# A two-layer transformer kernel on eight cores: the first layer's opening put in another order, and two late loads issued later

## Chip, cores and metric

The kernel runs as one program on the eight cores of one Trainium2 chip. Each core works on one batch entry and one half of the output columns; the cores do not talk to each other. The metric is the device time of the slowest core in microseconds (us), the median over runs.

## What is computed

Four residual blocks on `x` of shape (4, 512, 256), with a context of the same shape:

```
x = x + tanh(g_xattn[0]) * attention0(layernorm(x), ctx)   # 16 heads of 16, relative position bias
x = x + tanh(g_ffn[0])   * ffn0(layernorm(x))              # 1024 wide, sine transform, relu
x = x + tanh(g_xattn[1]) * attention1(layernorm(x), ctx)   # 16 heads, no bias, output product
x = x + tanh(g_ffn[1])   * experts1(layernorm(x))          # soft mixture of 16 experts x 16 slots
```

attention0, which the change touches, is

```
q = h @ Wq + bq;  k = ctx @ Wk + bk;  v = ctx @ Wv + bv     # split into 16 heads
scores = q k^T / 4 + bias[head, i - j];  out = softmax(scores) v
```

## The kernel before

The kernel is written straight onto the engines: each engine has its own hand-ordered list of instructions, semaphores carry the order between them, and every DMA but two is issued by SyncE (SP), in program order, on one hardware queue.

**Precision.** Queries and keys are split into three bf16 parts. The six useful products of parts are laid along the contraction, so that one head is a "stack" of 96 rows (`k.qs`, `k.ks`). Two more rows of the stack carry the negated row maximum, which comes in by a small DMA per pair of heads (`store_neg`, L531).

**Opening of layer 0 (PE L685 on, ACT L850 on, DVE L965 on).** While x is loaded and normalised, PE runs idle products (`first_fill`, `FIRST_FILL` = 20 of them, 512 columns each). Then it transposes the normalised x (`turned`), and ACT and DVE copy the result to `hT`. PE makes the "units": `pe_unit(KC)` is the query product for heads 0 to 7, `pe_unit(KC+1)` that for heads 8 to 15, `pe_unit(0)` and `pe_unit(1)` the same for the key. The query units read `hT`; the key units read `ctxT`, which needs no normalisation. ACT takes each unit out of its PSUM bank (`act_unit`, L177 and L178), and DVE (units KC and 0) or POOL (units KC+1 and 1) cuts it into its parts (`cut_unit`, L192 to L196).

**Two ways to a stack.** The first heads' stacks are made on chip by PE with selection matrices (`pe_spread`, L286) and copied by ACT (L297) and DVE (L302). The stacks of heads 8 to 15 go through DRAM: `store_parts(u)` writes the parts (L215), and `load_stacks(u, n)` reads them back as stacks (L227): n = 0 is two heads, 192 KB; n = 1 is the six others, heads 10 to 15, 576 KB. The change moves the two loads with n = 1.

**First maxima.** PE multiplies queries by keys of one head half by half (`first_maxima(step)`, L604; a head is two steps), DVE adds the bias and takes row maxima (L914), and after step 3 DVE negates the maxima of heads 0 and 1 (L928 to L933). PE turns the negation (`turn_neg`, L664), ACT copies it (`copy_neg`, L820) and SP stores it into the stacks.

**The loop over heads.** For head c, PE makes four score tiles (`scores(c, j)`, L621, L626 and L628), maxima for head c + 4, and the products with the values of six tiles before. `scores(d, 0)` of an even head waits for the `store_neg` DMA of its pair. SP's loop issues in this order for head c: the bias slab of head c + 6 (`load_slab`, L524, 320 + 160 KB, from c = 1 on), the broadcast of `vectors` at c = 2 (L586, 640 KB), weights of the next block from c = 3 on, and last, for even c, `store_neg` of the pair that starts at head c + 2. So the `store_neg` of heads 4 and 5, issued at c = 2, stands behind slabs 7 and 8 and the vectors in the queue.

Of the kernel before, what the change touches and what calls it, by code (L numbers as in the profile page):

```python
# [29 lines left out]
KC = D // P  # L30
# [22 lines left out]
TERMS = 6  # L53
# [31 lines left out]
NEAR = (8, 4)  # L85
FIRST_FILL = 20

# [45 lines left out]
class Projection:  # L133
# [95 lines left out]
    def pe_wait_stacks(self, pe, layer, d):  # L229
# [13 lines left out]
        elif c and n in (0, 2):  # L243
            for u in (c, KC + c):
                pe.wait_ge(self.stack_in[u][min(n, 1)], (layer + 1) * 16)

    SPREADS = ((0, QUERY, 0), (0, KEY, 0), (0, KEY, 1), (0, QUERY, 1), (0, KEY, 2), (0, QUERY, 2), (0, KEY, 3), (0, QUERY, 3),
               (1, QUERY, 0), (1, QUERY, 1))
    MADE_AT = {spread: 2 * n + 1 for n, spread in enumerate(SPREADS)}

    OUT_AT = {(0, QUERY, 0): (2, 0), (0, KEY, 0): (3, 1), (0, KEY, 1): (5, 1), (0, QUERY, 1): (7, 1), (0, KEY, 2): (9, 1),
              (0, QUERY, 2): (11, 1), (0, KEY, 3): (13, 1), (0, QUERY, 3): (15, 1), (1, QUERY, 0): (16, 2),
# [13 lines left out]
    def pool_selections(self, pool):  # L266

        pool.wait_ge(self.sel_done, 1)
        for w in (QUERY, KEY):
            for term, n in enumerate(ORDER[w]):  # L270
                pool.tensor_scalar(self.k.sel[w][:, :, n, :, :, term], self.k.ident[:, 0:64 * KC].rearrange("p (q m d) -> p q m d", m=2, d=DH), 1.0, 0.0,
                                   ALU.mult, ALU.add).then_inc(self.sel_done, 1)

    def pe_spread(self, pe, layer, w, p, banks):

        u = self.UNITS.index((w, 0))
        before = NEXT_SPREADS.index((w, p)) - 1 if layer == 0 and p else -1
        pe.wait_ge(self.sel_done, 1 + TERMS * (2 if w == KEY else 1))
        self.wait_high(pe, layer, u)
# [120 lines left out]
def attention_layer(k, a, layer):  # L400
# [74 lines left out]
    with ExitStack() as local:  # L475
# [12 lines left out]
        if biased:  # L488
# [15 lines left out]
                      **{(w, p): [b[:, :] for b in obank] for w in (KEY, QUERY) for p in range(1, 4)}}  # L504
        unit_bank = ({KC: sbank[1], 0: sbank[0], KC + 1: sbank[1], 1: sbank[0]} if biased else
                     {KC: sbank[0], KC + 1: sbank[1]})
# [10 lines left out]
        with nc.Block() as block:  # L517
            @block.sync
            def _(sp):
# [8 lines left out]
                def store_neg(p):  # L528

                    sp.wait_ge(neg_copied, pair0 + p + 1)  # L530
                    sp.dma_start(k.qs[KROWS:KALL, 2 * p:2 * p + 2, :], negT[:, p % 2, :]).then_inc(neg_in[p % 2], 16)  # L531
# [5 lines left out]
                def load_stacks(u, others):  # L537
                    pr.sp_stacks(sp, layer, u, others)

                if biased:  # L540
# [3 lines left out]
                    sp.dma_start(k.const[:, 0:C_EXT], a["const"][:, 0:C_EXT]).then_inc(ident_in, 16)  # L544
                    sp.dma_start(k.wt[0][:, QUERY], a["L0_w"][:, QUERY]).then_inc(w0_in[QUERY], 16)
                    sp.dma_start(k.ctxT[:, :, :], a["ctxT"]).then_inc(ctx_in, 16)
                    for n in (KEY, 2):
                        sp.dma_start(k.wt[0][:, n], a["L0_w"][:, n]).then_inc(w0_in[n], 16)
# [9 lines left out]
                    load_slab(NSLAB - 1)  # L558
                    for n in range(2):
                        for u in (KC + 1, 1):  # L560
                            load_stacks(u, n)
                else:
# [9 lines left out]
                for c in range(H):  # L572
# [17 lines left out]
                    if negates(c):  # L590
                        store_neg(c // 2 + 1)

            @block.tensor
            def _(pe):
# [101 lines left out]
                def spread(w, p):  # L696
                    pr.pe_spread(pe, layer, w, p, near_banks[w, p])
# [12 lines left out]
                for c in range(KC):  # L710
                    for t in range(NT):
                        last = pe.transpose(mbank[0][:, c, t * P:t * P + P], xn[:, t, c * P:c * P + P], k.ident)
                    last.then_inc(turned, 1)
                k.fill(pe, mbank[1][:, 1, :], 2 if biased else 3)
                pe.wait_ge(turn_taken, (layer + 1) * KC)
                if biased:
                    pe.wait_ge(w0_in[QUERY], 16)
                    pr.pe_unit(pe, layer, KC, unit_bank[KC][:, :], hT)
                    pe.wait_ge(ctx_in, 16)
                    pe.wait_ge(w0_in[KEY], 16)  # L720
                    pr.pe_unit(pe, layer, 0, unit_bank[0][:, :], k.ctxT)
                    pr.wait_high(pe, layer, KC)
                    pr.pe_unit(pe, layer, KC + 1, unit_bank[KC + 1][:, :], hT)
                    spread(QUERY, 0)
                    spread(KEY, 0)
                    pr.wait_high(pe, layer, KC + 1)
                    pe.wait_ge(w0_in[2], 16)
# [4 lines left out]
                    v_tile(1)  # L732
                    pr.wait_high(pe, layer, 0)
                    pr.pe_unit(pe, layer, 1, unit_bank[1][:, :], k.ctxT)
                    first_maxima(2, 3)
                    spread(KEY, 1)
# [62 lines left out]
            def _(act):  # L799
# [49 lines left out]
                if biased:  # L849
                    act.wait_ge(bias_scaled, 1)  # L850
                    for u in (KC, 0, KC + 1):
                        pr.act_unit(act, layer, u, unit_bank[u][:, :])
                    take_spread(QUERY, 0, (0, 1))
                    take_spread(KEY, 0, (0,))
                    k.warm(act, ACT.Exp)
# [40 lines left out]
            def _(dve):  # L896
# [103 lines left out]
                if not biased:  # L1000
# [6 lines left out]
                    dve.tensor_tensor(k.mup[:, 1], k.mu[:, :, :], k.mup[:, 0], ALU.subtract).then_inc(k.mu_step, 1)  # L1007
                pr.cut_unit(dve, layer, KC)
                if biased:
                    pr.cut_unit(dve, layer, 0)  # L1010
                first = KEY if biased else QUERY
                pr.dve_spread(dve, layer, first, 0, near_banks[first, 0], 1)
# [834 lines left out]
```

## Time and profile before

| | us |
|---|---|
| median of 3 runs (277.45 to 278.15) | 277.51 |
| the profiled execution, device time | 275.64 |
| its span, slowest core (core 7) | 273.8 |
| spans of the eight cores | 270.9 to 273.8 |
| PE busy in the span | 245.2 (90%) |
| DVE busy in the span | 211.8 (77%) |
| ACT busy in the span | 162.3 (59%) |

The span runs from the first to the last instruction of a core. The device time of the same execution is 1.84 us longer, and the median of the timed runs is another 1.87 us above that. Times in the rows are counted from the start of the core's span; where nothing else is said they are of core 7.

### The profile page before, as it was taken

The numbers are of one execution on the slowest core, as the hardware profiler recorded it, in microseconds if no ns is written. First come the engines' busy times: TensorE is split into PE (matmuls) and PEld (weight loads), VectorE is DVE, ScalarE is ACT, GpSimd is POOL, SyncE is SP. The second block draws the span as 40 slices with busy tenths as digits, with TensorE's granted clock in tenths as the row PEclk, the third lists the DMA queues.
The fourth block names the chain that finished last, engine by engine and source line by source line (L and its number), as shares of the span: only waits on it lengthen the run. The fifth ranks groups of instructions, "written<-read, shape, count | busy, mean of one in ns | idle before, by whom it ended". The sixth has DMA issues, their size and how long they took to land. (4 is left out here: it accounts for less than half of the span.)

```text
span 273.8 us, 5490 instructions; the slowest of 8 cores (270.9 to 273.8 us)
## 1 busy us (share of the span) xinstructions
PE 245.2 (90%) x2010; PEld 158.6 (58%) x2010; DVE 211.8 (77%) x441; ACT 162.3 (59%) x324; POOL 151.5 (55%) x196
## 2 busy tenths in 40 slices
PE   8599898999999999899899878689999986997894
PEld 3245554667566665567787423245666665644793
DVE  4458587767887999988975778999999999484613
ACT  3377585567665676457993642367777785337420
POOL 5656338466999779218865580267978863100000
PEclk9999999999999999999999999999999998899998
DMA  6779588884765220013300372530000000150001
GB/s 121 251 190 266 202 167 209 175 220 117 174 158 148 84 87 30 2 57 96 79 0 0 117 172 57 144 89 3 3 1 3 3 1 4 44 209 0 0 2 38
DMA packets 18805, 25.52 MB, mean 93 GB/s; under 512 B 2230, under 2 KB 13914, under 8 KB 18650
## 3 DMA queue, kind: packets, MB, share of 16 engines
q1 hardware_dynamic: 17722, 24.77, 34.4%
q10 hardware_dynamic: 1056, 0.39, 0.5%
q8 instruction: 16, 0.26, 0.4%
q14 instruction: 11, 0.09, 0.1%
HBM read 20.12 MB, written 4.98 MB: 92 GB/s over the span
## 5 line engine op out<-in xcount | busy, mean ns | idle before, releaser
L808 ACT ACTIVATE prob<-a_sb 128x512 f32<-128x512 f32 x128 | 74.3, 598 | 42.0 <-PE a_sb L628 24.0
L1118 POOL TENSOR_TENSOR remn<-prob 128x512 f16<-128x512 f32 x57 | 64.9, 1151 | 26.2 <-ACT prob L808 25.6
L914 DVE CUSTOM_DVE_ANT_0 a_mb<-a_mb,a_slabh 128x512 f32<-128x512 f32 x64 | 42.8, 713 | 16.8 <-issue 16.8
L940 DVE TENSOR_TENSOR remn<-prob 128x512 f16<-128x512 f32 x49 | 50.9, 1066 | 0.0
L621 PE MATMUL a_sb<-qs,ks 98*128 98x512 bf16 x128 | 48.5, 379 | 1.8 <-DMA qs<-a_negT 1.1
L604 PE MATMUL a_mb<-ks,qs 96*128 96x512 bf16 x128 | 37.8, 380 | 5.0 <-DVE a_mx L919 4.6
L919 DVE TENSOR_REDUCE a_mx<-a_mb 128x2 f32<-128x1024 f32 x32 | 37.5, 1208 | 1.9 <-PE a_mb L604 1.9
L656 PE MATMUL a_ob<-v,prob 128*128 128x49 bf16 x424 | 35.8, 186 | 3.2 <-DVE remn L940 3.0
L656 PEld LDWEIGHTS a_ob<-v,prob 128*128 128x128 bf16 x424 | 30.4, 98 | 11.0 <-DVE remn L940 5.4
L658 PE MATMUL a_ob<-v,remn 128*128 128x33 bf16 x424 | 34.7, 178 | 0.0
L626 PE MATMUL a_sb<-a_slabh,anti 128*128 128x256 f32 (+1 forms) x64 | 34.6, 540 | 0.0
L658 PEld LDWEIGHTS a_ob<-v,remn 128*128 128x128 f16 x424 | 26.7, 97 | 10.4 <-issue 0.7
L652 PEld LDWEIGHTS a_ob<-v,prob 128*128 128x128 f32 x176 | 23.0, 193 | 0.3
L628 PE MATMUL a_sb<-a_slabl,antih 128*128 128x256 f16 (+1 forms) x64 | 22.4, 350 | 0.0
L652 PE MATMUL a_ob<-v,prob 128*128 128x17 f32 x176 | 21.2, 253 | 0.0
L604 PEld LDWEIGHTS a_mb<-ks,qs 96*128 96x128 bf16 x128 | 11.3, 98 | 15.8 <-DVE a_mx L919 9.2
L621 PEld LDWEIGHTS a_sb<-qs,ks 98*128 98x128 bf16 x128 | 14.1, 110 | 5.2 <-issue 1.3
L192 POOL TENSOR_TENSOR prob<-prob,part 128x512 f32<-128x512 f32 x5 | 6.3, 1262 | 16.1 <-ACT prob L1230 11.0
L628 PEld LDWEIGHTS a_sb<-a_slabl,antih 128*128 128x128 f16 x64 | 6.1, 96 | 13.7 <-issue 11.4
L812 ACT ACTIVATE oraw<-a_ob 128x196 f32<-128x196 f32 x32 | 10.7, 334 | 5.2 <-PE a_ob L658 5.2
L626 PEld LDWEIGHTS a_sb<-a_slabh,anti 128*128 128x128 f32 x64 | 12.1, 190 | 0.7
L1188 PE MATMUL ff_hb<-ff_hTp,w1p 128*128 128x512 f32 x48 | 12.1, 398 | 0.3 <-ACT ff_hTp L1236 0.3
(247 smaller groups left out, 467.8 us busy)
## 6 DMA issues: line engine op xcount, KB each, us to landing
a_slabh<-bias_high SPq DMA_DIRECT2D x16, 320.0 KB, 4.8
a_slabl<-bias_low SPq DMA_DIRECT2D x16, 160.0 KB, 5.3
a_work<-in_L_ffn_W SPq DMA_DIRECT2D x8, 256.0 KB, 5.1
wt<-in_L_w SPq DMA_DIRECT2D x7, 256.0 KB, 5.9
key_stacks<-part SPq DMA_DIRECT2D x3, 384.0 KB, 3.0
qs<-query_stacks SPq DMA_DIRECT2D x2, 576.0 KB, 7.4
ks<-key_stacks SPq DMA_DIRECT2D x2, 576.0 KB, 7.9
qs<-in_L_ffn_w SPq DMA_DIRECT2D x1, 1024.0 KB
```

The source lines that it names most:

```text
L604: mm = pe.matmul(mbank[step % 2][:, m, :], k.qs[0:KROWS, d, t * P:t * P + P], k.ks[0:KROWS, d, :], start=True, stop=True)
L621: mm = pe.matmul(sbank[n % 2][:, :], k.ks[0:KALL, d, kt * P:kt * P + P], k.qs[0:KALL, d, :], start=True, stop=True)
L626: pe.matmul(sbank[n % 2][:, 0:cols], k.anti[:, :], slabh[:, d % NSLAB, x0:x0 + cols].bitcast(F32R), start=False, stop=True, skip_group_che ...
L628: mm = pe.matmul(sbank[n % 2][:, 0:cols], k.antih[:, :], slabl[:, d % NSLAB, x0:x0 + cols], start=False, stop=True, skip_group_check=True)
L652: mm = pe.matmul(obank[buf][:, qt * 64:qt * 64 + 1 + DH], prob[:, buf, kt, qt * P:qt * P + P], k.v32[:, WHOLE[layer].index(kt), d, :], sta ...
L656: pe.matmul(obank[buf][:, qt * 64:qt * 64 + VW], hi(buf, kt, qt), k.v[:, kt, d, :], start=kt == 0 and qt == 0, stop=False, skip_group_chec ...
L658: mm = pe.matmul(obank[buf][:, qt * 64:qt * 64 + VLO], remn[:, buf, kt, qt * P:qt * P + P], k.v[:, kt, d, 0:VLO], start=False, stop=kt == ...
L808: act.activation(prob[:, d % 2, kt, :], sbank[n % 2][:, :], ACT.Exp).then_inc(exp_done, 1)
L914: ins = dve.tensor_tensor_reduce(out=mbank[step % 2][:, m, :], in0=mbank[step % 2][:, m, :], in1=back, scale=1.0, scalar=LOWEST, op0=ALU.a ...
L919: dve.tensor_reduce(mx[:, p % 2, d % 2, 2 * g:2 * g + 2], mbank[step % 2][:, :, :], AX.X, ALU.max)\
L940: dve.tensor_tensor(remn[:, d % 2, kt, :], prob[:, d % 2, kt, :], high[:, d % 2, kt, 1::2], ALU.subtract).then_inc(lo_dve, 1)
L1118: pool.tensor_tensor(remn[:, c % 2, kt, :], prob[:, c % 2, kt, :], high[:, c % 2, kt, 1::2], ALU.subtract).then_inc(lo_pool, 1)
```

## The change

- Idle products before the first transposes: 32 instead of 20. The two idle products behind the transposes go.
- The key unit for heads 0 to 7 is made first, directly behind the transposes; then the query unit for heads 0 to 7 and the query unit for heads 8 to 15. ACT, DVE, the selections on POOL and the first two spreads follow the same order (key first). The PSUM banks of the units change with it.
- `first_maxima(2)` is made ahead of the key unit for heads 8 to 15 instead of behind it.
- SP loads ctxT and the key weights ahead of the query weights.
- The two `load_stacks(u, 1)` (576 KB each) move from SP's list ahead of the loop to the end of head 0's part of it, behind `store_neg(1)`.

```diff
-FIRST_FILL = 20
+FIRST_FILL = 32
...
-        for w in (QUERY, KEY):
+        for w in (KEY, QUERY):
             for term, n in enumerate(ORDER[w]):
...
-                    sp.dma_start(k.wt[0][:, QUERY], a["L0_w"][:, QUERY]).then_inc(w0_in[QUERY], 16)
                     sp.dma_start(k.ctxT[:, :, :], a["ctxT"]).then_inc(ctx_in, 16)
-                    for n in (KEY, 2):
+                    for n in (KEY, QUERY, 2):
                         sp.dma_start(k.wt[0][:, n], a["L0_w"][:, n]).then_inc(w0_in[n], 16)
...
                     load_slab(NSLAB - 1)
-                    for n in range(2):
-                        for u in (KC + 1, 1):
-                            load_stacks(u, n)
+                    for u in (KC + 1, 1):
+                        load_stacks(u, 0)
...
                     if negates(c):
                         store_neg(c // 2 + 1)
+                    if biased and c == 0:
+                        for u in (KC + 1, 1):
+                            load_stacks(u, 1)
...
-                k.fill(pe, mbank[1][:, 1, :], 2 if biased else 3)
+                if biased:
+                    pe.wait_ge(ctx_in, 16)
+                    pe.wait_ge(w0_in[KEY], 16)
+                    pr.pe_unit(pe, layer, 0, unit_bank[0][:, :], k.ctxT)
+                else:
+                    k.fill(pe, mbank[1][:, 1, :], 3)
                 pe.wait_ge(turn_taken, (layer + 1) * KC)
                 if biased:
                     pe.wait_ge(w0_in[QUERY], 16)
                     pr.pe_unit(pe, layer, KC, unit_bank[KC][:, :], hT)
-                    pe.wait_ge(ctx_in, 16)
-                    pe.wait_ge(w0_in[KEY], 16)
-                    pr.pe_unit(pe, layer, 0, unit_bank[0][:, :], k.ctxT)
+                    pr.wait_high(pe, layer, 0)
+                    pr.pe_unit(pe, layer, KC + 1, unit_bank[KC + 1][:, :], hT)
+                    spread(KEY, 0)
+                    spread(QUERY, 0)
                     pr.wait_high(pe, layer, KC)
-                    pr.pe_unit(pe, layer, KC + 1, unit_bank[KC + 1][:, :], hT)
-                    spread(QUERY, 0)
-                    spread(KEY, 0)
-                    pr.wait_high(pe, layer, KC + 1)
                     pe.wait_ge(w0_in[2], 16)
                     v_tile(0)
                     first_maxima(0)
                     pr.wait_spread_out(pe, layer, KEY, 0)
                     first_maxima(1)
                     v_tile(1)
-                    pr.wait_high(pe, layer, 0)
+                    first_maxima(2)
+                    pr.wait_high(pe, layer, KC + 1)
                     pr.pe_unit(pe, layer, 1, unit_bank[1][:, :], k.ctxT)
-                    first_maxima(2, 3)
+                    first_maxima(3)
...
-                    for u in (KC, 0, KC + 1):
+                    for u in (0, KC, KC + 1):
                         pr.act_unit(act, layer, u, unit_bank[u][:, :])
+                    take_spread(KEY, 0, (0,))
                     take_spread(QUERY, 0, (0, 1))
-                    take_spread(KEY, 0, (0,))
...
-                pr.cut_unit(dve, layer, KC)
                 if biased:
                     pr.cut_unit(dve, layer, 0)
+                pr.cut_unit(dve, layer, KC)
```

## Rows read from the trace of the kernel before

**Rows 1.** Timeline of PE, opening: start, us, line, tile, count [idle before, releaser].
```profile
0.99 6.89 PE L1710 MATMUL a_mb<-ones 128*128 128x512 bf16 x20 [0.99 <-POOL ones L1068]
10.45 1.07 PE L712 MATMUL a_mb<-const,a_work 128*128 128x128 f32 x8 [2.57 <-ACT a_work L838]
11.35 0.59 PE L1702 MATMUL a_mb<-identb 128*128 128x512 bf16 x2
12.30 1.99 PE L168 MATMUL a_sb<-a_work,wt 128*128 128x512 f32 x4 [0.35 <-DVE a_work L999]
...
15.84 1.88 PE L168 MATMUL a_sb<-a_work,wt 128*128 128x512 f32 x4
17.55 2.92 PE L286 MATMUL a_mb<-part,sel 128*96 128x512 bf16 x12
```

**Rows 2.** Landing of the key weights, issued at 3.53: size, us to landing.
```profile
wt<-in_L_w SPq DMA_DIRECT2D x1, 256.0 KB, 7.7
```

**Rows 3.** Timeline of ACT, opening.
```profile
14.39 0.69 ACT L177 ACTIVATE prob<-a_sb,const 128x512 f32<-128x512 f32 x1 [2.67 <-PE a_sb L168]
...
27.93 1.24 ACT L297 ACTIVATE qs<-a_ob 96x512 bf16<-96x512 f32 x2 [0.35 <-PE a_ob L286]
```

**Rows 4.** Timeline of DVE: maxima step 2, first negation, step 14.
```profile
25.26 0.69 DVE L914 CUSTOM_DVE_ANT_0 a_mb<-a_mb,a_slabh 128x512 f32<-128x512 f32 x1 [0.74 <-issue]
...
28.00 0.17 DVE L928 TENSOR_SCALAR a_negf<-a_mx 128x8 f32<-128x8 f32 x1
...
52.27 0.69 DVE L914 CUSTOM_DVE_ANT_0 a_mb<-a_mb,a_slabh 128x512 f32<-128x512 f32 x1 [0.58 <-issue]
```

**Rows 5.** Timeline of PE: first negation turned, first score tile, head 4's first.
```profile
29.64 0.22 PE L664 MATMUL a_sb<-identb,a_neg 128*16 128x128 bf16 x1 [1.10 <-DVE a_neg L933]
...
33.78 0.38 PE L621 MATMUL a_sb<-qs,ks 98*128 98x512 bf16 x1
...
56.09 0.38 PE L621 MATMUL a_sb<-qs,ks 98*128 98x512 bf16 x1
```

**Rows 6.** Timeline of SP's DMA issues.
```profile
36.63 1.90 SPq L227 DMA_DIRECT2D ks<-key_stacks  x1
...
44.84 0.53 SPq L524 DMA_DIRECT2D a_slabh<-bias_high  x1
...
47.67 0.58 SPq L586 DMA_DIRECT2D vectors<-in_vectors  x1
52.90 0.67 SPq L531 DMA_DIRECT2D qs<-a_negT  x1
```

**Rows 7.** Landings of issues at 35.77 (near key), 36.63, 45.41, 47.67.
```profile
ks<-key_stacks SPq DMA_DIRECT2D x1, 192.0 KB, 5.9
...
ks<-key_stacks SPq DMA_DIRECT2D x1, 576.0 KB, 10.1
...
a_slabl<-bias_low SPq DMA_DIRECT2D x1, 160.0 KB, 3.2
...
vectors<-in_vectors SPq DMA_DIRECT2D x1, 640.0 KB, 8.1
```

**Rows 8.** Stretches of 2 us; the last two columns are DMA share and GB/s.
```profile
32.00:34.00 2.00, 2.00 (x11) 1.10 (x9) 1.41 (x6) 2.00 (x5) 0.72 (x2) 1.00 1.01 339
...
48.00:50.00 2.00, 2.00 (x15) 1.47 (x15) 1.54 (x5) 0.80 (x3) 0.97 (x2) 1.00 0.84 24
```

**Rows 9.** Timelines of SP and PE, layer 1: a negation's store and its tile.
```profile
170.43 0.69 SPq L531 DMA_DIRECT2D qs<-a_negT  x1
...
172.36 0.38 PE L621 MATMUL a_sb<-qs,ks 98*128 98x512 bf16 x1 [0.86 <-DMA qs<-a_negT]
```

**Rows 10.** Core 1: timeline of PE; a stretch (granted clock third from last).
```profile
10.68 1.27 PE L712 MATMUL a_mb<-const,a_work 128*128 128x128 f32 x8 [3.45 <-ACT a_work L838]
...
12.74 3.00 PE L168 MATMUL a_sb<-a_work,wt 128*128 128x512 f32 x4
...
12.50:14.00 1.50, 1.50 (x3) 0.74 (x3) 0.19 (x1) 0.00 (x0) 1.50 (x5) 0.50 0.09 24
```

More of the change, by code:

```diff
@@ L245, in pe_wait_stacks @@
                 pe.wait_ge(self.stack_in[u][min(n, 1)], (layer + 1) * 16)
-    SPREADS = ((0, QUERY, 0), (0, KEY, 0), (0, KEY, 1), (0, QUERY, 1), (0, KEY, 2), (0, QUERY, 2), (0, KEY, 3), (0, QUERY, 3),
+    SPREADS = ((0, KEY, 0), (0, QUERY, 0), (0, KEY, 1), (0, QUERY, 1), (0, KEY, 2), (0, QUERY, 2), (0, KEY, 3), (0, QUERY, 3),
                (1, QUERY, 0), (1, QUERY, 1))
     MADE_AT = {spread: 2 * n + 1 for n, spread in enumerate(SPREADS)}
-    OUT_AT = {(0, QUERY, 0): (2, 0), (0, KEY, 0): (3, 1), (0, KEY, 1): (5, 1), (0, QUERY, 1): (7, 1), (0, KEY, 2): (9, 1),
+    OUT_AT = {(0, KEY, 0): (1, 1), (0, QUERY, 0): (3, 0), (0, KEY, 1): (5, 1), (0, QUERY, 1): (7, 1), (0, KEY, 2): (9, 1),
               (0, QUERY, 2): (11, 1), (0, KEY, 3): (13, 1), (0, QUERY, 3): (15, 1), (1, QUERY, 0): (16, 2),
@@ L277, in pe_spread @@
         before = NEXT_SPREADS.index((w, p)) - 1 if layer == 0 and p else -1
-        pe.wait_ge(self.sel_done, 1 + TERMS * (2 if w == KEY else 1))
+        pe.wait_ge(self.sel_done, 1 + TERMS * (1 if w == KEY else 2))
         self.wait_high(pe, layer, u)
@@ L504, in attention_layer @@
                       **{(w, p): [b[:, :] for b in obank] for w in (KEY, QUERY) for p in range(1, 4)}}
-        unit_bank = ({KC: sbank[1], 0: sbank[0], KC + 1: sbank[1], 1: sbank[0]} if biased else
+        unit_bank = ({0: sbank[0], KC: sbank[1], KC + 1: sbank[0], 1: sbank[0]} if biased else
                      {KC: sbank[0], KC + 1: sbank[1]})
```

## The prediction, on record before the changed kernel was run

> **What bounds the kernel now.** I read the page first: the slowest core spans 273.8 us and PE is busy for 90% of it, so the question is when PE can start and where it waits. Then I read PE's timeline of the first 60 us. In the opening PE is held by a chain: x is loaded and normalised, the transposes start at 10.45, the query unit at 12.30 behind DVE's copy of the transposes, the spreads at 17.55 [rows 1]. At 29.64 PE has waited 1.10 us for DVE's negation; the first score tile is at 33.78 [rows 5]. From there PE runs nearly without a gap through sixteen heads, so a microsecond won before 33.78 is worth a microsecond at the end, and a wait put into PE's loop costs its full length. Last I read SP's issues and their landings, since one edit moves 1,152 KB within SP's queue [rows 6, 7].
>
> **The opening, step by step (core 7).** The transposes issue until 11.35, where the two idle products stand now [rows 1]. The key unit needs ctxT and the key weights. The weights are the later of the two: issued at 3.53, they land 7.7 us later, at 11.2 [rows 2]; with the query weights' 256 KB out of the way both should be there by about 10.5. So the key unit starts at 11.37. Units follow each other at 1.71 us (15.84 to 17.55 [rows 1]): the query unit at 13.1, after the copy of the transposes which is done by 12.3, the second query unit at 14.8, the spreads at 16.5 instead of 17.55: 1.0 us won. Dropping the two idle products is in this sum, as the key unit takes their place. ACT starts its first unit 2.09 us after PE does (14.39 against 12.30 [rows 1, 3]), so at 13.4, and is done with three at 18.0. DVE cuts the key from 14.7 to 16.5 and the query to 18.4; the second spread's third product waits for that by about 0.1 us. The selections on POOL are made before the spreads begin, in either order, and are covered. The semaphore values and the banks that change with the order add no wait: the second query unit's bank is free at 14.7, when ACT has taken the key unit.
>
> The maxima: steps 0 and 1 reach DVE at 20.85, and a step takes 1.27 us. Today DVE then idles 0.74 us and starts step 2 at 25.26, because PE makes the key unit for heads 8 to 15 first [rows 4]. With `first_maxima(2)` ahead of that unit, step 2 runs at 23.4, and step 3, made behind the unit at 24.8, runs from 25.0 to 26.3. The negation starts at 26.4 instead of 28.00 [rows 4] and is done by 27.3 to 27.9. ACT is next in line: it leaves the key unit at about 25.85, and the two spreads behind it let PE go at 28.0. So the turn of the negation moves from 29.64 to about 28.0, and PE's work from there to the first score tile, 4.14 us without a gap [rows 5], moves with it: first tile at 32.1 instead of 33.78. **I take a lead of 1.7 us.** From below: if everything hung on ACT's takes of the spreads, which end at 28.65 instead of 29.17 (27.93 + 1.24 [rows 3]), it would be 0.5; from above 1.9.
>
> **More idle products.** Twenty end at 7.88 [rows 1]. Two take 0.59 us and one 0.38 [rows 1, 5], so they are 0.21 apart and twelve more end at 10.4 to 10.5. On core 7 that just reaches the transposes (10.45) and costs nothing. On a core whose x comes early it can cost up to a microsecond, but such a core has this much in hand on the slowest. On core 1 PE idled 3.45 us ahead of the transposes; its granted clock then read 0.50, that is 1.2 instead of 2.4 GHz, and the first unit took 3.00 us instead of 1.99 [rows 1, 10]. The longer filling closes that gap: a gain of about 1.0 us on a core that falls in it. Core 7 did not, so this is nothing in the sum, and I take 0.2 for it in going to the median.
>
> **The late loads.** Today the two loads of 576 KB are issued ahead of the loop, the second at 36.63 [rows 6], and they land by 46.7 (10.1 us after issue [rows 7]), in a time when nothing else is wanted. Behind `store_neg(1)` they take exactly the place in the queue that slab 7 has now (44.84 [rows 6]), and slabs 7 and 8 and the vectors stand behind them. What this adds: the last near load lands at 41.7 (35.77 + 5.9) and the late ones at 46.7 [rows 7], so 5.0 us for 1,152 KB. The bounds are 3.5 us, at the 339 GB/s of the best stretch [rows 8], and 5.8. Against it, the queue moves almost nothing from 48 to 50 (24 GB/s at a share of 0.84 [rows 8]), a hole that a fuller queue may partly fill: 0 to 1.8 us back, I take 0.9. So what stands behind lands about 4.1 us later in the shifted clock.
>
> Who waits for it? Slab 7 lands at 48.6 (45.41 + 3.2 [rows 7]) and DVE wants it at 52.27 [rows 4], 3.7 us in hand; slab 8 has about as much. DVE is then late by half a microsecond, in a loop in which it idles longer than that (0.58 before this step alone [rows 4]), and this costs nothing. If the whole 5.8 came on top, DVE would be 2.1 late and might hold PE by some of it, in place of part of the wait that follows. But `store_neg` of heads 4 and 5 is issued at 52.90 behind the vectors [rows 6], and `scores(4, 0)` at 56.09 [rows 5] waits for it. On an empty queue a negation's store takes 1.93 us from issue to the tile that waits for it (170.43 to 172.36 [rows 9]), so here it could be there at 54.83: 1.26 us in hand. The vectors land at 55.77 (47.67 + 8.1 [rows 6, 7]), so this store comes through just as the queue runs dry. If it has to stay behind the vectors, I take it to be ready 0.4 us ahead of their landing: 55.4 + 4.1 = 59.5, against 56.09. **PE waits 3.4 us**, and behind it in PE's list stands the whole loop. Bounds: 3.5 - 1.8 - 0.7 = 1.0 us, and 5.8 - 0.7 = 5.1 us. Net 3.4 - 1.7 = 1.7 us slower.
>
> That transfers keep their order is read from the landings: the near key load, 192 KB, needs 5.9 us behind a full queue [rows 7]. The Trainium skill says on this ("DMA: Bandwidth & Descriptors", Queues, rings and completion order) that each DMA engine consumes descriptors in ring order, and that one copy may use fewer than all the engines. By that the negation's store is held as long as its own engines are behind, which supports the forecast's sign and leaves its size open.
>
> **Sum.** The profiled execution has 275.64 around its span of 273.8. With the change: 275.64 - 1.7 + 3.4 = 277.3. The median before is 1.87 above the profiled execution; I carry this over and take off 0.2 for the idle products: 277.5 + 1.7 - 0.2 = **279.0 us**.
>
> **Rivals.**
> 1. *The negation's store is not held*: its few packets pass. Then the lead stays: 277.5 - 1.7 = 275.8, and with the clock won on a bad core 274.8. For it: no store of the first layer is late today. Against it: the one in question meets a queue that has just run dry, so that proves little. It decides as soon as the time added behind the loads is under 2.3 us. Chance 0.3.
> 2. *Lead and wait cancel*: the loads take 3.5 to 4.3 us and the hole is filled, which gives a wait of 1.0 to 2.4 and 276.8 to 278.3. Chance 0.2.
> 3. *The wait also costs the clock.* PE idles over 3 us in the loop; core 1 lost 1.0 us on one unit after 3.45 us idle [rows 10]. The time would be 280.2. The Trainium skill ("TensorE: Matmul & The Clock Gate", Why this matters for your kernels) warns of idle gaps between bursts of matmuls for that reason, and core 1 agrees. Chance 0.1.
> 4. The forecast, 278.3 to 279.9: chance 0.4.
> 5. The change might not do what it says: if the key weights landed after 12.3, the front would be no earlier. Their row puts them a microsecond before that even now; this is inside the lead's bound of 0.5.
>
> So faster 0.3, within 0.3% (0.83 us, about what a measurement of this kernel can tell from no change) 0.2, slower 0.5. The range, 275.2 to 280.4, reaches from rival 1 to rival 3; the likeliest case alone has 278.3 to 279.9.
>
> **What would show it.** Right: the key unit at about 11.4, the first negation turned at 28.0, the first score tile near 32.1; then the late loads issued at about 43, the vectors landing near 58 and the first tile of head 4 with 2 to 4 us of idle time ahead of it, released by the negation's store. Wrong: that tile at 54.4 with no idle time; a first score tile later than 33; or PE waiting for DVE, because slab 7 is late.

## The result: slower by 4.6 us, and the profile after

The changed kernel takes **282.05 us** (median of 4 runs, 281.62 to 283.37), against 277.48 for the kernel before (median of 4, 275.72 to 278.15). The ratio is 1.0191, with a 95% interval of 1.0145 to 1.0237. The forecast was 279.0, with a range up to 280.4: the sign and the place of the loss were right, and the size was not. The ratios leave out executions in which the cores of a die ran at a lower clock than the rest, and executions more than 1.5% above their kernel's fastest; where the second rule drops some that only the kernel's own waits lengthened, the mean with them is given too.

The page of the changed kernel's profiled execution (282.18 us, span 280.4, slowest core again core 7): the granted clock in 40 slices, and the group of the first product of a score tile, with its busy time, mean and idle time ahead of it.

```profile
span 280.4 us, 5510 instructions; the slowest of 8 cores (272.1 to 280.4 us)
PE   8999999859999999899899888768999988998894
PEclk9999999957999999999999999999999997899998
L622 PE MATMUL a_sb<-qs,ks 98*128 98x512 bf16 x128 | 50.4, 394 | 5.8 <-DMA qs<-a_negT 5.1
```

Two things are new. In the eighth and ninth slices (49 to 63 us) PE is busy for less of the time, and in the ninth and tenth (56 to 70 us) the granted clock is 0.5 and 0.7. And one group of matmuls waited 5.1 us for the negation's store, `qs<-a_negT`.

PE's timeline on core 7, opening and then the first tiles of heads 0, 2 and 4:

```profile
10.43 1.07 PE L713 MATMUL a_mb<-const,a_work 128*128 128x128 f32 x8 [0.18 <-ACT a_work L842]
11.33 1.88 PE L168 MATMUL a_sb<-ctxT,wt 128*128 128x512 f32 x4
16.49 1.89 PE L286 MATMUL a_mb<-part,sel 128*96 128x512 bf16 x8
...
28.31 0.22 PE L665 MATMUL a_sb<-identb,a_neg 128*16 128x128 bf16 x1
...
32.45 0.38 PE L622 MATMUL a_sb<-qs,ks 98*128 98x512 bf16 x1
...
45.14 0.38 PE L622 MATMUL a_sb<-qs,ks 98*128 98x512 bf16 x1
...
59.13 0.61 PE L622 MATMUL a_sb<-qs,ks 98*128 98x512 bf16 x1 [4.25 <-DMA qs<-a_negT]
```

The first negation is turned at 28.31, where it was 29.64, and the first score tile is at 32.45, where it was 33.78 [rows 5]: a lead of 1.33 us. Head 4's first tile is at 59.13 instead of 56.09 [rows 5], with 4.25 us of idle time ahead of it, released by the store. Its first product takes 0.61 us where the others take 0.38: the clock has already fallen.

SP's issues on core 7, and the landings of the two late loads, the second halves of slabs 7 and 8 and the vectors (KB each, us from issue to landing), which answer to [rows 6, 7]:

```profile
42.76 0.68 SPq L531 DMA_DIRECT2D qs<-a_negT  x1
43.48 0.46 SPq L227 DMA_DIRECT2D qs<-query_stacks  x1
43.98 0.50 SPq L227 DMA_DIRECT2D ks<-key_stacks  x1
...
45.11 1.37 SPq L524 DMA_DIRECT2D a_slabl<-bias_low  x1
...
47.39 0.82 SPq L524 DMA_DIRECT2D a_slabl<-bias_low  x1
48.25 0.78 SPq L584 DMA_DIRECT2D vectors<-in_vectors  x1
51.54 0.68 SPq L531 DMA_DIRECT2D qs<-a_negT  x1
...
69.91 0.68 SPq L531 DMA_DIRECT2D qs<-a_negT  x1
```

```profile
qs<-query_stacks SPq DMA_DIRECT2D x1, 576.0 KB, 6.8
ks<-key_stacks SPq DMA_DIRECT2D x1, 576.0 KB, 8.9
...
a_slabl<-bias_low SPq DMA_DIRECT2D x1, 160.0 KB, 8.9
...
a_slabl<-bias_low SPq DMA_DIRECT2D x1, 160.0 KB, 9.4
...
vectors<-in_vectors SPq DMA_DIRECT2D x1, 640.0 KB, 11.2
```

The vectors land at 48.25 + 11.2 = 59.45; before it was 55.77, and with the lead it would have been about 54.4. So with the lead taken out the vectors land 5.0 us later. The store issued at 51.54 lets PE go at 59.13, 0.3 us ahead of the vectors' landing and 7.6 us after its issue.

Slab 7, which stands right behind the late loads, lands at 45.11 + 8.9 = 54.0, where it was 48.6 [rows 6, 7]: with the lead of 1.36 us that core 7 then has, that is 6.8 us later. Slab 8 lands at 47.39 + 9.4 = 56.8; before, it was issued at 47.04 and landed at 53.1, which makes 5.0. Its landing before:

```profile
a_slabl<-bias_low SPq DMA_DIRECT2D x1, 160.0 KB, 6.1
```

DVE needs slab 7 for its next maxima. The products that it reduces there were made by PE at 50.27, and the slab had just landed when it went on at 54.10, so it is the slab that it waited for, and not the PE group that the row names:

```profile
54.10 0.06 DVE L912 MEMSET a_tick<- 128x1 f32 x1 [3.77 <-PE a_mb L605]
```

Stretches of core 7. The columns are the stretch, its length, busy time of PE, PEld, DVE, ACT and POOL, then granted clock, DMA share and GB/s:

```profile
48.00:50.00 2.00, 2.00 (x25) 1.20 (x24) 1.25 (x5) 0.95 (x3) 1.86 (x2) 1.00 0.97 207
...
56.00:58.00 2.00, 0.00 (x0) 0.00 (x0) 1.42 (x6) 0.00 (x0) 0.39 (x2) 0.66 1.06 276
58.00:60.00 2.00, 0.87 (x4) 0.50 (x5) 0.00 (x0) 0.00 (x0) 0.20 (x1) 0.50 0.91 262
60.00:62.00 2.00, 2.00 (x14) 1.04 (x13) 0.91 (x4) 0.60 (x1) 0.00 (x0) 0.50 0.94 349
62.00:64.00 2.00, 2.00 (x12) 2.00 (x11) 1.04 (x3) 0.60 (x1) 0.81 (x1) 0.50 0.15 57
64.00:66.00 2.00, 2.00 (x7) 0.65 (x7) 0.00 (x0) 0.66 (x2) 0.24 (x1) 0.50 0.00 0
66.00:68.00 2.00, 2.00 (x24) 1.23 (x23) 1.40 (x5) 0.70 (x3) 1.04 (x1) 0.78 0.04 8
68.00:70.00 2.00, 2.00 (x22) 1.49 (x20) 1.49 (x6) 2.00 (x7) 0.00 (x0) 1.00 0.00 0
```

From 58 to 66 the granted clock is 0.50, that is 1.2 instead of 2.4 GHz, and from 60 on PE, busy all the time, issues 7 to 14 instructions in two microseconds where it issues 22 to 24 afterwards. The hole at 48 to 50 is indeed filled: 207 GB/s, where it had 24 [rows 8].

**The sum on core 7.** Take three points in time, and the kernel before at each: head 2's first tile 46.50 (now 45.14), head 4's first tile 56.09 (now 59.13), and the issue of the store for heads 6 and 7, 63.28 (now 69.91). Up to the first the change wins 1.36. From the first to the second it loses 13.99 - 9.59 = 4.40, which is the wait (the row of the tile has 4.25). From the second to the third it loses 10.78 - 7.19 = 3.59, in which nothing waits: that is the clock. -1.36 + 4.40 + 3.59 = 6.6 us, and the spans differ by 280.4 - 273.8 = 6.6. Nothing else in the profile moves the end.

The same reading for all eight cores of that execution, ordered by the wait; "distance" is from head 4's first tile to the issue of the store for heads 6 and 7, which is 7.19 us on core 7 before:

| core | wait, us | distance, us | above 7.17 | span, us |
|---|---|---|---|---|
| 0 | 1.41 | 7.17 | 0 | 272.1 |
| 6 | 2.71 | 8.68 | 1.51 | 274.4 |
| 4 | 2.92 | 8.75 | 1.58 | 275.1 |
| 2 | 3.09 | 10.35 | 3.18 | 278.9 |
| 3 | 3.15 | 10.25 | 3.08 | 277.6 |
| 5 | 3.69 | 11.09 | 3.92 | 279.7 |
| 1 | 4.12 | 8.76 | 1.59 | 276.7 |
| 7 | 4.25 | 10.78 | 3.61 | 280.4 |

Every core waits, and the seven that wait longest pay a second time, 1.5 to 3.9 us, after the wait is over. Core 0 waits 1.41 us, pays nothing afterwards and ends first. On none of the eight does PE stand idle for more than 0.25 us between the two points of "distance".

### The profile page after: what moved, and what is told of

Read it like the earlier page. It is cut to its first block and busy times, and to the rows that moved or that the text cites. A ratio compares the mean times of both kernels' runs of the same rounds, so it can differ in the third digit from the quotient of the medians.

```text
span 280.4 us, 5510 instructions; the slowest of 8 cores (272.1 to 280.4 us)
## 1 busy us (share of the span) xinstructions
PE 251.6 (90%) x2020; PEld 161.6 (58%) x2020; DVE 212.1 (76%) x441; ACT 162.1 (58%) x324; POOL 152.1 (54%) x196
## 5 line engine op out<-in xcount | busy, mean ns | idle before, releaser
L622 PE MATMUL a_sb<-qs,ks 98*128 98x512 bf16 x128 | 50.4, 394 | 5.8 <-DMA qs<-a_negT 5.1
L944 DVE TENSOR_TENSOR remn<-prob 128x512 f16<-128x512 f32 x49 | 50.2, 1051 | 0.0
L605 PE MATMUL a_mb<-ks,qs 96*128 96x512 bf16 x128 | 38.9, 388 | 5.3 <-DVE a_mx L923 4.6
L657 PE MATMUL a_ob<-v,prob 128*128 128x49 bf16 x424 | 36.4, 188 | 2.7 <-DVE remn L944 2.5
L627 PE MATMUL a_sb<-a_slabh,anti 128*128 128x256 f32 (+1 forms) x64 | 35.9, 561 | 0.0
L659 PEld LDWEIGHTS a_ob<-v,remn 128*128 128x128 f16 x424 | 27.4, 98 | 11.6 <-issue 2.6
L653 PEld LDWEIGHTS a_ob<-v,prob 128*128 128x128 f32 x176 | 23.9, 199 | 0.3
L629 PE MATMUL a_sb<-a_slabl,antih 128*128 128x256 f16 (+1 forms) x64 | 23.0, 359 | 0.0
L653 PE MATMUL a_ob<-v,prob 128*128 128x17 f32 x176 | 21.9, 258 | 0.0
```

Of the source, the lines that this page charges most:

```text
L605: mm = pe.matmul(mbank[step % 2][:, m, :], k.qs[0:KROWS, d, t * P:t * P + P], k.ks[0:KROWS, d, :], start=True, stop=True)
L622: mm = pe.matmul(sbank[n % 2][:, :], k.ks[0:KALL, d, kt * P:kt * P + P], k.qs[0:KALL, d, :], start=True, stop=True)
L627: pe.matmul(sbank[n % 2][:, 0:cols], k.anti[:, :], slabh[:, d % NSLAB, x0:x0 + cols].bitcast(F32R), start=False, stop=True, skip_group_che ...
L629: mm = pe.matmul(sbank[n % 2][:, 0:cols], k.antih[:, :], slabl[:, d % NSLAB, x0:x0 + cols], start=False, stop=True, skip_group_check=True)
L653: mm = pe.matmul(obank[buf][:, qt * 64:qt * 64 + 1 + DH], prob[:, buf, kt, qt * P:qt * P + P], k.v32[:, WHOLE[layer].index(kt), d, :], sta ...
L657: pe.matmul(obank[buf][:, qt * 64:qt * 64 + VW], hi(buf, kt, qt), k.v[:, kt, d, :], start=kt == 0 and qt == 0, stop=False, skip_group_chec ...
```

## Experiments

Theory A: the late loads, put ahead of slab 7, hold up the store of heads 4 and 5; PE's wait costs its length, and the clock that falls during it costs as much again; the new opening alone wins. Rival theories are named with the runs. Ratios are to the kernel before, run beside each group on the same chip; its medians were 277.36, 278.09 and 276.09 us for the three groups. Waits are those of the eight cores of the profiled execution.

### Splitting the change in two

**New opening, late loads where they were before** (the edit is against the changed kernel, as in every experiment that does not say "the kernel before"):

```
                     load_slab(NSLAB - 1)
-                    for u in (KC + 1, 1):
-                        load_stacks(u, 0)
+                    for n in range(2):
+                        for u in (KC + 1, 1):
+                            load_stacks(u, n)
...
                         store_neg(c // 2 + 1)
-                    if biased and c == 0:
-                        for u in (KC + 1, 1):
-                            load_stacks(u, 1)
```

> The whole opening of the changed kernel, but the two late loads where the kernel before has them, ahead of the loop. If the late loads' place is the whole loss (they hold the store of heads 4 and 5's negation, and the idle wait brings PE's clock down), this is faster than before by the lead the trace of the changed kernel shows at its first score tile, 1.3 us: about 276.2 us, with head 4's first tile near 54.8 on the slowest core and no wait ahead of it. If instead the store of heads 2 and 3's negation is now held by the late loads, up to 0.9 us of the lead is lost again at head 2's first tile. If the opening itself were the loss, it would stay near 282.

Measured: ratio **0.992 [0.9884, 0.9955]**, profiled execution 273.91 us, spans 269.5 to 272.1. No core waits ahead of head 4. This is the best kernel of the study. It doesn't keep the whole lead everywhere: on cores 4 and 7 the store of heads 2 and 3 now meets the late loads in the queue, and PE waits 0.75 and 0.56 us at head 2. Core 7:

```profile
46.23 0.39 PE L620 MATMUL a_sb<-qs,ks 98*128 98x512 bf16 x1 [0.56 <-DMA qs<-a_negT]
```

**The kernel before with the loads moved** (the same two edits the other way round, on the kernel before):

> The kernel before with the late loads alone moved behind head 0's store. If the place in the queue is the cause: a wait of about 4 us ahead of head 4's first tile, half clock for 3 to 10 us behind it, and a time of 277.5 + 4 + 2 to 4 = 283.5 to 285.5 us. If the wait came from the opening being earlier, it would be small here and the time near 277.5.

Measured: ratio **1.0266 [1.0178, 1.0353]**; waits 4.34, 2.54, none, 3.37, 3.91, 2.65, 1.80, 4.43. The clock fell behind the four longest (spans 280.9 to 283.6) and not behind 2.65, 2.54 and 1.80 (272.8 to 275.7). Its core 7, PE's tile and a stretch behind it:

```profile
61.15 0.61 PE L623 MATMUL a_sb<-qs,ks 98*128 98x512 bf16 x1 [4.43 <-DMA qs<-a_negT]
```

```profile
62.00:64.00 2.00, 2.00 (x14) 1.03 (x13) 0.89 (x4) 0.60 (x1) 0.25 (x2) 0.50 0.87 266
```

So the parts add up within their intervals: -0.8% for the opening and +2.7% for the loads, against +1.9% for both; that they meet to the decimal is luck, as both together, measured again below, gave +2.6%. The wait and the half clock belong to the loads alone.

**The kernel before with 32 idle products** (`FIRST_FILL = 32`, nothing else):

> The kernel before with 32 idle products in the opening instead of 20, nothing else. Theory A (they only close the gap ahead of the transposes on cores whose x comes late): no half clock in the opening on any core, the slowest core unchanged within 0.5 us, 276.8 to 277.6 us, ratio 0.997 to 1.000. Theory B (they hold up the transposes on early cores): slower by up to 1 us, ratio 1.002 to 1.004. The lead of the opening (1.5 us for everything together) would then be the new order alone.

Measured: ratio **1.000 [0.9977, 1.0023]**. On cores whose x comes late the filling now reaches the transposes, as on its core 1, where PE had idled 3.45 us before [rows 10]:

```profile
0.99 9.92 PE L1710 MATMUL a_mb<-ones 128*128 128x512 bf16 x32 [0.99 <-POOL ones L1068]
10.75 1.04 PE L712 MATMUL a_mb<-const,a_work 128*128 128x128 f32 x8
```

The filling by itself neither wins nor costs anything measurable on the slowest core. So the win of the opening is its order, of products and of loads. On that core 1 the filling did pay: from the transposes to the first score tile it took 23.3 us (10.75 to 34.04), before 24.55 (10.68 to 35.23).

**The new opening with 20 idle products** (the first kernel of this section with `FIRST_FILL = 20`):

> The opening alone, as in the run before, but with 20 idle products instead of 32. If the idle products matter only on cores that fall to half clock in the opening (two of eight in the profile before, 1.0 us each), the two kernels differ by 0 to 1 us: 276.0 to 277.0 us. If the front key product and the order make the whole gain, it is as fast as with 32, 276.0.

Inconclusive as a time: one execution of eight is left, and there is no ratio. Its profile still shows where the short filling matters. On core 3 the clock falls in the opening:

```profile
11.01 1.06 PE L711 MATMUL a_mb<-const,a_work 128*128 128x128 f32 x8 [3.37 <-ACT a_work L840]
```

```profile
11.00:14.00 3.00, 3.00 (x11) 1.77 (x12) 0.69 (x1) 0.60 (x1) 2.99 (x8) 0.70 0.53 157
```

From the start of the transposes to the first score tile core 3 takes 23.3 us (11.01 to 34.28) and core 7, with 3.93 us idle and the same fall, 23.4; cores 0, 1 and 2 take 22.0 with 1.93 to 2.93 us idle and no fall, as core 7 of the changed kernel does with 32 (10.43 to 32.45). So the longer filling is worth some 1.3 us on a core where the clock would fall, and nothing on those three.

### Where the loads can go

**Behind the store of heads 4 and 5** (`c == 0` becomes `c == 2` in the moved lines):

> The changed kernel with the late loads two heads later, behind the store of heads 4 and 5's negation instead of behind that of heads 2 and 3. The queue theory says that both stores now meet a queue without them, so no wait at head 2 or head 4; slab 9 and the store of heads 6 and 7 stand behind 1,152 KB, which need 5 us, and that store is issued 10 us later. Expected: 276.1 us. If any place in the loop costs, because the transfers slow the loop down while they run, it would be near 282.

Measured: ratio **1.0076 [1.0028, 1.0123]**, slower than the 276.1 us expected, because the wait moves on to the next store, at head 6's first tile: 1.79, 2.70, 2.13, 2.16, 1.73, 0.50, 0.42, 1.20. (At head 4 three cores still wait 0.20 to 0.58.) The half clock follows it on the first five cores and on none of the other three; the spans of the five are 274.2 to 278.1 against 270.7 to 271.9. Core 3:

```profile
66.32 0.39 PE L622 MATMUL a_sb<-qs,ks 98*128 98x512 bf16 x1 [2.16 <-DMA qs<-a_negT]
```

```profile
68.00:70.00 2.00, 2.00 (x10) 1.59 (x9) 1.84 (x6) 0.60 (x1) 1.76 (x4) 0.50 0.96 318
```

**Half of the move**: only the late key load, 576 KB, is issued behind `store_neg(1)`; the late query load stays ahead of the loop.

> The changed kernel, but only one of the two late loads (576 KB of keys) moved behind head 0's store, the other where the kernel before has it. If the wait is the time that the moved bytes add ahead of the store, less the 1.2 us that were in hand, half the bytes leave 5.0/2 = 2.5 us added instead of 5.0: a wait of 1.5 to 2 us, the clock falling on some of the cores, and 278 to 280 us. If the wait is a matter of the second load alone, it is the same as with both.

Measured: ratio **0.9954 [0.9911, 0.9996]** over five executions. A sixth, at 279.58 with one core at 277.8, is left out of it; with it the mean is 276.4 us against 277.2 for the kernel before, no longer clear of noise. Waits: 0.35, none, none, 1.64, 1.64, 1.07, 0.24, 0.89. Half the bytes leave five cores of eight under 0.9 us; the cover is about that large. On cores 3 and 4 the clock falls (spans 275.7, 275.3), on core 5 with 1.07 us it doesn't (271.4). Core 3, then core 5:

```profile
56.91 0.39 PE L622 MATMUL a_sb<-qs,ks 98*128 98x512 bf16 x1 [1.64 <-DMA qs<-a_negT]
```

```profile
60.00:62.00 2.00, 2.00 (x8) 1.14 (x8) 0.00 (x0) 0.00 (x0) 0.98 (x1) 0.50 0.18 67
```

```profile
56.03 0.39 PE L622 MATMUL a_sb<-qs,ks 98*128 98x512 bf16 x1 [1.07 <-DMA qs<-a_negT]
```

```profile
58.00:60.00 2.00, 2.00 (x21) 1.39 (x21) 1.26 (x5) 1.12 (x3) 1.35 (x1) 1.00 0.73 216
```

**Vectors behind the store of heads 4 and 5**, so that 640 KB less stand ahead of it:

```
-                        if c == 2:
-                            sp.dma_start(k.vectors[...], a["vectors"]...)
                     if negates(c):
                         store_neg(c // 2 + 1)
+                    if biased and c == 2:
+                        sp.dma_start(k.vectors[...], a["vectors"]...)
```

> The changed kernel with the 640 KB broadcast of the vectors issued behind the store of heads 4 and 5's negation instead of ahead of it; the late loads stay behind head 0's store. If the store waits for whatever bulk was issued ahead of it, it loses the vectors' 3 us of the 4.2 us and a wait of about 1 us is left: 277 to 278 us. If the late loads hold it by themselves, the wait and the time (282) stay.

Measured: ratio **1.0143 [1.008, 1.0207]**, from three executions, in one of which (281.83) four cores had a mean clock of 0.91 to 0.92; the other two took 280.03 and 280.59, above the 277 to 278 expected. The waits shrink to none, 1.13, none, 2.17, 1.89, none, none, 2.06, and the clock falls behind 2.06 on core 7 alone (span 278.8, the others 270.8 to 276.0), not behind 2.17 and 1.89. So bytes issued ahead of the store lengthen PE's wait, as expected; but one core is enough to set the time. And now slab 7 shows: on cores 1 and 7 PE waits another 0.95 and 0.80 us for DVE, right behind the store's wait. Core 7:

```profile
59.17 1.01 PE L605 MATMUL a_mb<-ks,qs 96*128 96x512 bf16 x2 [0.80 <-DVE a_mx L918]
```

**Both query loads, near and late, brought forward**, with the new opening and the key loads ahead of the loop too:

```
                     store_neg(0)
+                    for n in range(2):
+                        load_stacks(KC + 1, n)
                     store_parts(1)
                     load_slab(NSLAB - 1)
                     for n in range(2):
-                        for u in (KC + 1, 1):
-                            load_stacks(u, n)
+                        load_stacks(1, n)
```

> New opening with both late loads ahead of the loop as before, but both query loads (192 and 576 KB) moved ahead of the stores of the key parts, into a stretch in which the queue moves little. The bulk then ends about 1.5 us earlier (near 45 us), the store of heads 2 and 3 (43.1) is let through sooner, and the 0.7 to 0.9 us lost at head 2 on two cores is gone: 275.0 to 275.9 us, ratio 0.990 to 0.994. Rival: the key parts and slab 6 are pushed back by 2 to 4 us and PE or DVE waits for them at heads 2 to 4: 276.5 to 279.

Measured: ratio **1.0006 [0.997, 1.0043]**: a miss, and this ratio flatters it. It stands on seven of twelve executions; the five left out took 280.3 to 282.5 us with one or two long cores each and no core's mean clock under 0.96. Over all twelve the mean is 278.4, against 276.1 for the kernel before. None of the five was profiled, so what happened on their long cores is not shown. In the profiled one, on core 7, the query load went early, but the key parts are now stored behind it and come through late, and the key loads, which need them, are issued only at 39.76 (the first of them was issued at 35.03 in the changed kernel). The store of heads 2 and 3 is held all the same. SP and PE of core 7:

```profile
39.76 0.82 SPq L227 DMA_DIRECT2D ks<-key_stacks  x2
42.46 0.68 SPq L531 DMA_DIRECT2D qs<-a_negT  x1
```

```profile
45.78 0.39 PE L621 MATMUL a_sb<-qs,ks 98*128 98x512 bf16 x1 [0.78 <-DMA qs<-a_negT]
```

### Is it SP's queue that holds the store?

The store of heads 4 and 5 alone is issued by ScalarE, right behind its own copy of the turned negation:

```
-                    if negates(c):
+                    if negates(c) and not (biased and c == 2):
                         store_neg(c // 2 + 1)
...
                     act.activation(negT[:, p % 2, :], turn_bank(p), ACT.Copy)...
+                    if biased and p == 2:
+                        act.wait_ge(neg_copied, pair0 + p + 1)
+                        act.dma_start(k.qs[KROWS:KALL, 2 * p:2 * p + 2, :], negT[:, p % 2, :])...
```

> The changed kernel, but the one store that is late (heads 4 and 5's negation, 4 KB) is issued by ScalarE on its own queue; all the bulk stays as it is. If order within SyncE's queue holds it, the store overtakes the bulk: the wait of 4.2 us falls under 1 us, the clock stays up, and the time is about 276.5 us. If the DMA engines themselves are too busy to serve it, the wait stays above 2 us and the time at 279 to 282.

Measured: ratio **1.0232 [1.0162, 1.0302]**; waits 4.21, 4.11, 5.03, 5.23, 3.08, 3.02, 2.79, 3.36. Nothing is gained. ScalarE and PE on core 3:

```profile
51.65 1.11 ACTq L827 DMA_DIRECT2D qs<-a_negT  x1
```

```profile
60.22 0.61 PE L622 MATMUL a_sb<-qs,ks 98*128 98x512 bf16 x1 [5.23 <-DMA qs<-a_negT]
```

A store of 4 KB takes 8.6 us with no bulk ahead of it in its own queue, against 1.93 when the queue is empty [rows 9]. So its place in SP's queue isn't needed to hold it. The DMA engines are busy at a share of 0.75 to 1.05 on this core from 52 to 60, which leaves their load as the holder. Together with the run before, in which 640 KB issued behind the store instead of ahead of it shortened the wait, this says that bulk issued earlier holds the store, on whichever of the two queues it stands. That is worked out from waits; which part of the engines' work holds it was not resolved.

The same execution shows that a wait of some 3 us need not bring the clock down. Core 4 waited 3.08 us, kept its clock and ended at 273.7, first of the eight; the others ended at 276.0 to 283.8:

```profile
57.91 0.39 PE L622 MATMUL a_sb<-qs,ks 98*128 98x512 bf16 x1 [3.08 <-DMA qs<-a_negT]
```

```profile
60.00:64.00 4.00, 4.00 (x45) 2.52 (x44) 3.74 (x12) 2.62 (x7) 2.37 (x4) 1.00 0.49 186
```

### Does the clock cost time by itself?

**Idle products in the wait**: the changed kernel, with 14 idle products on PE ahead of the wait.

```
+                    if biased and kt == 0 and d == 4:
+                        pe.wait_ge(exp_done, tile0 + n - 1)
+                        k.fill(pe, sbank[n % 2][:, :], 14)
                     if kt == 0 and d % 2 == 0:
                         pe.wait_ge(neg_in[d // 2 % 2], ...)
```

> The changed kernel with 14 idle products (3.0 us at the full clock) on PE in front of its wait for head 4's store, written into the bank that head 4's first tile then overwrites. The wait itself stays; PE is only kept busy in it. If the half clock behind the wait comes from PE standing idle, it stays at 2.4 GHz and the time falls by the clock's share, 3 to 3.6 us: about 278.5 to 279 us. If the clock falls for another reason, or if it costs nothing, the time stays at 282.

The first time this gave no ratio. Cores 1 to 7 of its profile had spans of 273.0 to 277.0 and no half clock behind the wait, though 2.51 us of idle time remained on core 3. Core 0 did not do as well (span 282.6): behind the products it waited 0.64 us for the store, then 2.86 us for DVE, which was itself late for slab 7, and from 62 to 72 its clock was about 0.50:

```profile
62.95 1.01 PE L605 MATMUL a_mb<-ks,qs 96*128 96x512 bf16 x2 [2.86 <-DVE a_mx L921]
```

As the question decides the size of the loss, it was run again beside the changed kernel:

> The changed kernel itself, again, beside the next run. All theories: 281 to 283 us, ratio 1.015 to 1.022. PE waits 1.4 to 4.3 us at head 4's first tile on every core. If the clock is part of the price, half clock (0.50) follows the wait again on the cores where it is over 1.5 us, and there alone.

> The changed kernel with 14 idle products on PE (about 3.1 us) ahead of the wait for the negation's store of heads 4 and 5; the store comes when it comes. Theory A (wait and clock both cost: 3.0 us of wait net of the lead, 3.6 of clock on the slowest core): the place of that tile in time stays, no half clock behind it, and the time falls by 2 to 3.6 us against the changed kernel, to 278.5 to 280. Theory B (half clock costs nothing, since the loop is held by DVE or ACT there): the time stays at 281 to 283 or rises.

Measured: the changed kernel again 283.13 us, ratio **1.0261 [1.0221, 1.0301]**; with idle products 281.44, ratio **1.0123 [1.006, 1.0185]**. The second ratio stands on three of six executions: the three left out, the profiled one among them, took 281.57 to 282.77 with no core's mean clock under 0.96, so they are this kernel's own. Over all six executions of each the means are 283.32 and 280.85, 2.5 us apart; the slowest of the six with the products (282.77) is just above the fastest without (282.60), and all others lie below. By the ratios alone it would be 3.8 us, which is too much. The products bring the store no sooner. Core 0 with them, PE and a stretch:

```profile
54.21 3.18 PE L1709 MATMUL a_sb<-identb 128*128 128x512 bf16 x14
57.75 0.39 PE L625 MATMUL a_sb<-qs,ks 98*128 98x512 bf16 x1 [0.35 <-DMA qs<-a_negT]
```

```profile
60.00:62.00 2.00, 2.00 (x20) 1.14 (x19) 1.26 (x5) 1.10 (x3) 1.52 (x2) 1.00 0.68 236
```

On cores 0, 1, 2 and 7 the distance from head 4's first tile to the next store's issue is 7.17 to 7.19 us, as before the change; without the idle products it was 8.77 to 11.09 on the eight cores. On cores 3 and 5, 3.45 and 1.82 us of idle time remained behind the products, the clock fell and the distance was 10.31 and 10.10. So the cores that keep the clock lose nothing behind the wait, and those that lose it lose about 3 us. The rival, that half clock costs nothing because other engines hold the loop there, is refuted. The gain in time is smaller than the 3.6 us of the slowest core's clock, as the products do not protect every core, and the slowest of the eight counts.

## Why the prediction was wrong

**The opening: right in mechanism, the lead 0.4 us too large.** The key unit at 11.33 (11.37 predicted) and the spreads at 16.49 (16.5) are as worked out. Then DVE begins the maxima at 21.05 instead of 20.85, step 3 at 25.39 instead of 25.0 and the negation at 26.82 instead of 26.4. The turn is at 28.31 (28.0) and the first tile 4.14 us behind it, as said: 1.33 us, not 1.7. The opening alone gives 0.8%.

**Idle products: right.** The filling alone has a ratio of 1.000; the 0.2 us taken for it in going to the median can't be told from that. The gain on a core that falls, 1.0 us as forecast, is 1.2 to 1.3 by the two runs.

**The late loads: 0.9 us too small in sum, and the terms don't hold one by one.** They were issued at 43.48 and 43.98 (about 43 predicted). I had 5.0 us for 1,152 KB less 0.9 for the hole at 48 to 50, 4.1 in sum; it was 5.04 for the vectors on core 7. That isn't the 5.0 with nothing taken back. Slab 7 lands 6.8 us later, more than the upper bound of 5.8, for which the prediction gives no working; slab 8, behind it, and the vectors land 5.0 later. So the loads cost more than I took, and about 1.8 us came back over the hole, which is now filled; that core 7 ends at 5.0 is luck. On the eight cores slab 7 lands 5.0 to 8.4 us later and the vectors 3.1 to 7.3, each with its own lead taken out. From 46 to 60 the queue moved 207 to 276 GB/s, below the 339 of the best stretch before [rows 8].

**Slab 7: worse than forecast, and hidden.** DVE was to be half a microsecond late. It began at 54.10 instead of 52.27 - 1.36 = 50.91 [rows 4]: 3.2 us late, after 3.77 us idle. In this execution that cost PE nothing on any core: on core 7 DVE had caught up by 57.4, and PE stood until 59.13 for the store. It is a second wait behind the first: where the store's wait was shorter or filled, PE waited 0.80, 0.95 and 2.86 us for DVE.

**The wait: right in place, releaser and kind.** By the points in time it cost 4.40 us, where I had 3.4. With the lead taken out of the clock, the vectors land 5.04 later than before (I had 4.1), head 4's tile comes 0.32 ahead of that (I had 0.4), and the tile stood 0.32 behind their landing before: 5.04 - 0.32 - 0.32 = 4.40. So 0.9 of the 1.0 that is missing is the loads and the hole together. Net of the lead the loss is 3.04 us against 1.7. That its place in SP's queue is what keeps the store back, as I read it from the landings, is refuted by the store on ScalarE's queue. The Trainium skill ("DMA: Bandwidth & Descriptors", Queues, rings and completion order) was cited for that order within a ring; the landings on core 7 follow the order of issue to within 0.6 us and so agree with it, but the run shows that another ring is no way round: 8.6 us there, 7.6 in SP's.

**The clock: the step that failed.** The forecast's sum held the cost of the clock at nothing. I had it as the third rival, with a chance of 0.1 and a price of 1.2 us (280.2 instead of 279.0), where core 1's loss on one unit was 1.0 [rows 10]. Both were too small. It happened on seven cores of eight in this execution, and cost 3.59 us on the slowest. The price of one unit was the wrong measure: the clock stays low behind the wait until about 67 us, while PE is busy without a gap, so everything that it does there is dearer, not one unit. With idle products in the wait, cores that kept the clock paid nothing there. The Trainium skill ("TensorE: Matmul & The Clock Gate", Why this matters for your kernels) warns of idle gaps between bursts; the trace agrees, and here the fall came also behind waits of 1.64 us (half of the move) and 1.73 to 2.70 (loads behind heads 4 and 5).

**From the profile to the median.** My sum for the profiled execution was 277.3, and it took 282.18. Of these 4.9 us, 1.3 are the lead and the wait, 3.6 the clock. To the median I had added 1.67; in fact the median was 0.13 below the profiled execution. The profiled execution before, at 275.64, was faster than each of the four timed runs, so the offset that I carried over was chance, and this covered part of the miss: 282.05 against 279.0.

**The rivals.** That the store isn't held, or that lead and wait cancel, is refuted by the waits of all eight cores. The key weights were not late. In rival 2 the wait was given as 1.0 to 2.4 us; by the prediction's own terms it is 3.5 - 1.8 - 0.7 to 4.3 - 1.8 - 0.7, that is 1.0 to 1.8.

**Open.** When exactly a wait brings the clock down: it did behind none of the single waits up to 1.41 us and behind all above 3.1, and between 1.64 and 3.08 it went either way; core 0 with the idle products fell behind 0.64 and 2.86 us close together. Why it then stays low longer on one core than on another with the same wait (cores 1 and 7 in the table). What in the DMA engines holds a small store on a queue of its own. How much of the wait would be left to DVE and slab 7 if the store came in time. And why the changed kernel lost 1.9% in one measurement and 2.6% in the other, on intervals that barely meet.

## What to carry to other kernels

A load moved behind one small store stands ahead of the next one, so before a bulk transfer is moved in a queue that also carries small stores on PE's path, add its time to each of those stores, and to each load that another engine needs, in turn, and compare with the time each has in hand. When the sum shows PE waiting some microseconds in a loop that PE bounds, price the clock as well, for the slowest of the cores: in the changed kernel waits of 2.7 to 4.3 us cost another 1.5 to 3.9 behind their own length. Test an opening and a moved load apart, since the sum of a good and a bad edit tells neither: the opening alone was worth 0.8%.

## What the runs showed of the hardware that was not expected

- A store of 4 KB on a queue of its own took 8.6 us while SP's queue moved bulk; one on SP's queue, with that queue empty, took 1.93 us.
- The granted clock was 0.50 behind waits as short as 1.64 us, and stayed there while PE was busy (on core 7 from 60 to 66 us); it was 1.00 behind a wait of 3.08 us on another core.
- Fourteen idle products in the wait, 3.18 us of work that leaves no result, made the changed kernel some 2.5 us faster in the mean of six executions.
- A stretch in which the queue moved 24 GB/s was filled to 207 GB/s. The loads that did it delayed the slab right behind them by 6.8 us and what stood further back by 5.0.
